# Sixteen image pairs written out without engine loops, with constant waits and a ring numbered through

**Trace summary.** One profiled execution on the slowest core, in us unless ns is written; L12 is line 12 of the kernel. 1 busy time (PEld: TensorE's weight loads), 2 busy tenths in 40 slices (PEclk: granted clock), 3 DMA queues, 4 the chain that ended last, 5 costly groups with the idle time before them and its releaser, 6 DMA issues.

```text
span 4870.2 us, 99174 instructions
## 1 busy us (share of the span) xinstructions
PE 4738.3 (97%) x29928; PEld 1485.2 (30%) x29928; DVE 3500.1 (72%) x4081; ACT 2998.9 (62%) x3553; POOL 4031.3 (83%) x1922
## 2 busy tenths in 40 slices
PE   7878999999999999999999999999999999999999
PEld 5551223232232323223232323223232322323222
DVE  3559777777777777777777777777777777777772
ACT  8864666666666656666566656666566665666665
POOL 0005998999889888998889889998889998898997
PEclk9987999999999999999999999999999999999999
DMA  9650101010110101010110101011010101101000
GB/s 267 179 151 16 31 19 41 19 41 19 31 29 22 39 21 40 20 42 21 28 32 19 41 20 41 19 31 29 20 41 19 41 21 35 25 22 27 13 13 17
DMA packets 182517, 194.68 MB, mean 40 GB/s; under 512 B 96224, under 2 KB 171328, under 8 KB 179648
## 3 DMA queue, kind: packets, MB, share of 16 engines
q1 hardware_dynamic: 181952, 187.78, 15.5%
HBM read 110.64 MB, written 49.99 MB: 33 GB/s over the span
## 4 chain that ended last, share of the span: by engine, by line
PE 91%; ACT 4%; DMA 2%; DVE 2%; issue 1%; POOL 0%; SPq 0%; POOLq 0%; DVEq 0%; ACTq 0%
PE bank L670 51%; PE ring L656 17%; PE ring L633 11%; PE bank L623 7%; PE bank L605 2%; DMA xbuf<-in_x 2%; DVE maxes L952 1%; ACT qk L737 1%; ACT values L737 1%; ACT sums L737 1%; PE ring L566 1%; PE bank L611 1%; ACT big L743 1%; PE bank L597 1%; POOL sums L547 0%
## 5 line engine op out<-in xcount | busy, mean ns | idle before, releaser
L547 POOL TENSOR_TENSOR sums<-sums,big 128x896 f32<-128x896 f32 x1792 | 3782.0, 2110 | 288.2 <-POOL sums L547 220.0
L952 DVE TENSOR_REDUCE maxes<-ring 128x2 f32<-128x896 f32 x2800 | 3037.6, 1090 | 1112.7 <-PE ring L633 1097.2
L828 ACT ACTIVATE big<-ring 128x896 f32<-128x896 f32 (+1 forms) x2800 | 2567.5, 917 | 1722.5 <-PE ring L656 1652.0
L670 PE MATMUL bank<-big,values 128*64 128x448 f32 x11200 | 2727.5, 566 | 0.0
L656 PE MATMUL ring<-qk 51*128 51x448 bf16 x5600 | 1022.4, 362 | 20.8 <-issue 18.3
L633 PE MATMUL ring<-qk 48*128 48x448 bf16 x5600 | 1009.2, 357 | 21.8 <-DVE maxes L952 19.5
L656 PEld LDWEIGHTS ring<-qk 51*128 51x128 bf16 x5600 | 268.6, 93 | 1887.3 <-issue 1617.5
L670 PEld LDWEIGHTS bank<-big,values 128*64 128x64 f32 x11200 | 556.2, 135 | 793.2 <-issue 793.0
L547 POOL TENSOR_TENSOR sums<-big 128x896 f32<-128x896 f32 x112 | 233.4, 2084 | 210.3 <-ACT big L828 206.7
L633 PEld LDWEIGHTS ring<-qk 48*128 48x128 bf16 x5600 | 331.7, 93 | 109.3 <-DVE maxes L952 42.1
L623 PE MATMUL bank<-big,ones 128*32 128x448 f32 x3136 | 361.0, 544 | 0.0
(11 more groups left out here) (82 smaller groups left out, 1160.5 us busy)
## 6 DMA issues: line engine op xcount, KB each, us to landing
xbuf<-in_x SPq DMA_DIRECT2D x18, 1568.0 KB, 11.4
big<-inverse_rows SPq DMA_DIRECT2D x224, 112.0 KB, 2.9
out<-xbuf SPq DMA_DIRECT2D x112, 224.0 KB, 2.0
xbuf<-in_x SPq DMA_DIRECT2D x98, 224.0 KB, 2.5
conv_rows<-big SPq DMA_DIRECT2D x16, 784.0 KB, 5.6
big<-conv_rows SPq DMA_DIRECT2D x15, 784.0 KB, 5.3
qk<-part_rows SPq DMA_DIRECT2D x96, 98.0 KB
sums<-sums SPq DMA_DIRECT2D x22, 413.2 KB, 4.1
```

Source lines behind the costliest of these rows:

```text
L547: nc.gpsimd.tensor_tensor(acc, sl[0] if n == 0 else acc, sl[-1], ALU.add).then_inc(pool_added, 1)
L670: m = nc.tensor.matmul(pv[CH * b:CH * b + CH, 0:CW], v[parity(p)][:, j, CH * b:CH * b + CH], probs[:, j, b, :], start=(j == 0), stop=(j == ...
L828: nc.scalar.activation(slot(j, rows), ring[2 * s % RING][0:rows, :, 0:CW], ACT.Exp).then_inc(exp_done, 1)
L952: nc.vector.tensor_reduce(maxes[0:rows, :, j, c], ring[slot][0:rows, :, 0:CW], AX, ALU.max).then_inc(reduced, 1)
```

**Starting point.**

- time, median of 3 runs: 4878.48 us (4871.59 to 4882.26)
- profiled execution: time, span: 4872.55 us, 4870.2 us
- instructions: 99174
- PE busy: 4738.3 us (97%)
- DVE busy: 3500.1 us (72%)
- ACT busy: 2998.9 us (62%)
- POOL busy: 4031.3 us (83%)
- chain of waits: PE 91%, ACT 4%, DMA 2%, DVE 2%, issue 1%
- instruction queues: 277 + 288 packets, 4.54 + 2.36 MB

**Reference program.**

```python
def _L1_conv_ref(x, Wq, bq, Wk, bk, Wv, bv, gamma):
    ...
    xf = x.reshape(b, c, n)                      # 32 x 64 x 3136
    q = jnp.einsum('oc,bcn->bon', Wq, xf) + bq[None, :, None]   # 8 rows
    k = jnp.einsum('oc,bcn->bon', Wk, xf) + bk[None, :, None]
    v = jnp.einsum('oc,bcn->bon', Wv, xf) + bv[None, :, None]
    att = jax.nn.softmax(jnp.einsum('bcn,bcm->bnm', q, k), axis=-1)
    out = jnp.einsum('bcm,bnm->bcn', v, att)
    out = out.reshape(b, c, h, w)
    return gamma[0] * out + x
```

**Modification.**

`p`, a pair of (loop register or None, number), becomes a plain number from 0 to 15, and the loops go from all engines. Every wait is then on a constant, and the carrier increments go. Slots of the ring are counted over all steps of all pairs, so the waits at steps 0 and 1 are the same as at other steps. The base of 1000 on the semaphore `reduced` goes.

```diff
         def at(p, per, c=0):
-            r, n = p
-            return n * per + c if r is None else r * (2 * per) + (n * per + c)
+            return p * per + c
...
+        def score_slot(p, s):
+            return (2 * (STEPS * p + s)) % RING
+
+        def tile_slot(p, s):
+            return (2 * (STEPS * p + s) + 1) % RING
+
+        def lead_slot(m):
+            return (2 * (m - LEAD) + 1) % RING
...
         def drive(eng, body):
-            body((None, 0), False, True)
-            with eng.Fori(0, (PAIRS - 2) // 2) as it:
-                for u in (1, 2):
-                    body((it, u), True, True)
-            body((None, PAIRS - 1), True, False)
+            for n in range(PAIRS):
+                body(n, n > 0, n < PAIRS - 1)
...
-        def wait_apart(eng, semaphore, value):
-            eng.wait_ge(semaphore, value)
-            if not isinstance(value, int):
-                eng.sem_inc(carrier[eng.engine], 1)
...
# score() on PE
-                slot = 2 * s % RING
+                slot = score_slot(p, s)
...
-                if s == 0 and is_first(p):
-                    pe.wait_ge(reduced, BASE + LEAD - 2)
-                elif s == 0:
-                    pe.wait_ge(exp_done, at(p, STEPS))
-                elif s == 1:
-                    pe.wait_ge(reduced, at(p, STEPS, BASE + LEAD - 1))
-                elif p[0] is None and p[1] == PAIRS - 1 and s - 2 + LEAD >= STEPS:
+                if p == PAIRS - 1 and s - 2 + LEAD >= STEPS:
                     pe.wait_ge(exp_done, at(p, STEPS, s - 2))
                 else:
-                    pe.wait_ge(reduced, at(p, STEPS, BASE + s - 2 + LEAD + 1))
+                    pe.wait_ge(reduced, at(p, STEPS, s - 2 + LEAD + 1))
...
# body() on PE
-                            if s == 0:
-                                pe.wait_ge(reduced, at(p, STEPS, BASE + LEAD))
+                            if s == 0 and is_first(p):
+                                pe.wait_ge(reduced, LEAD)
                             else:
-                                wait_apart(pe, exp_done, at(p, STEPS, s))
-                            tile(q, m, (2 * s + 1) % RING)
+                                pe.wait_ge(exp_done, at(p, STEPS, s))
+                            tile(q, m, tile_slot(p, s))
...
# SyncE's issue order, before: pair 0, six iterations of two pairs, pairs 13, 14 and 15
-            body((None, 0), False, True)
-            with sp.Fori(0, (PAIRS - 2) // 2 - 1) as it:
-                for u in (1, 2):
-                    body((it, u), True, True)
-            for n in (PAIRS - 3, PAIRS - 2):
-                body((None, n), True, True)
-            body((None, PAIRS - 1), True, False)
+            drive(sp, body)
```

More of the change, by code:

```diff
@@ L48 @@
 RING = 3
-BASE = 1000
 PE_FIRST = 18
@@ L249, in build @@
         out_done = [sem(f"out_done{i}") for i in range(2)]
-        carrier = {e.engine: sem(f"carrier_{n}")
-                   for n, e in (("sp", nc.sync), ("act", nc.scalar), ("pe", nc.tensor), ("dve", nc.vector))}
         CONSTS = 7
@@ L258, in at @@
         def at(p, per, c=0):
-            r, n = p
-            return n * per + c if r is None else r * (2 * per) + (n * per + c)
+            return p * per + c
         def nxt(p, d):
-            return p[0], p[1] + d
+            return p + d
         def is_first(p):
-            return p[0] is None and p[1] == 0
+            return p == 0
         def row_of(p):
-            r, n = p
-            return n if r is None else r * 2 + n
+            return p
         def parity(p):
-            return p[1] % 2
+            return p % 2
+        def score_slot(p, s):
[4 more added lines that the diff above has]
+            return (2 * (m - LEAD) + 1) % RING
         def acc_of(p, c):
-            return (p[1] + c) % 2
+            return (p + c) % 2
         def drive(eng, body):
-            body((None, 0), False, True)
-            with eng.Fori(0, (PAIRS - 2) // 2) as it:
-                for u in (1, 2):
-                    body((it, u), True, True)
-            body((None, PAIRS - 1), True, False)
+            for n in range(PAIRS):
+                body(n, n > 0, n < PAIRS - 1)
         def steps_of(prep):
             return range(STEPS if prep else STEPS + TAIL)
-        def wait_apart(eng, semaphore, value):
-            eng.wait_ge(semaphore, value)
-            if not isinstance(value, int):
-                eng.sem_inc(carrier[eng.engine], 1)
         def misc_of(p, carry, prep):
@@ L390, in conv_to_sbuf @@
             def conv_to_sbuf(p):
-                wait_apart(sp, x2_ready, at(p, CHUNKS))
+                sp.wait_ge(x2_ready, at(p, CHUNKS))
                 sp.dma_start(conv_in, conv_dram[row_of(p)]).then_inc(conv_back, 16)
@@ L399, in parts_to_dram @@
                                                     (misc_taken, taken)]):
-                    wait_apart(sp, ready, value)
+                    sp.wait_ge(ready, value)
                     dst = parts_dram[lo:hi, :, t].rearrange("c s i n -> (c s) i n")
@@ L404, in parts_from_dram @@
             def parts_from_dram(p):
-                wait_apart(sp, parts_out, at(p, 96, 96))
-                if p[0] is not None or p[1] > 1:
-                    wait_apart(sp, scores_ready, at(nxt(p, -1), STEPS))
+                sp.wait_ge(parts_out, at(p, 96, 96))
+                if p > 1:
+                    sp.wait_ge(scores_ready, at(nxt(p, -1), STEPS))
                 for b in range(2):
@@ L417, in shifts @@
                 first, n = shift_first(c), SHIFT_BLOCKS[c] - shift_first(c)
-                wait_apart(sp, misc_taken, taken)
+                sp.wait_ge(misc_taken, taken)
                 for b in range(2):
@@ L421, in shifts @@
                     sp.dma_start(dst, shift[n * b:n * b + n, :, :]).then_inc(shift_out, 16)
-                wait_apart(sp, shift_out, at(p, 32 * CHUNKS, 32 * (c + 1)))
+                sp.wait_ge(shift_out, at(p, 32 * CHUNKS, 32 * (c + 1)))
                 for b in range(2):
@@ L428, in z_to_dram @@
             def z_to_dram(p, c, taken):
-                wait_apart(sp, misc_taken, taken)
+                sp.wait_ge(misc_taken, taken)
                 if c > 0 or not is_first(p):
-                    wait_apart(sp, z_in, at(p, 16 * CHUNKS, 16 * c))
+                    sp.wait_ge(z_in, at(p, 16 * CHUNKS, 16 * c))
                 sp.dma_start(z_dram, z_raw[0:128:32, :]).then_inc(z_out, 16)
             def z_from_dram(p, c):
-                wait_apart(sp, z_out, at(p, 16 * CHUNKS, 16 * (c + 1)))
+                sp.wait_ge(z_out, at(p, 16 * CHUNKS, 16 * (c + 1)))
                 sp.dma_start(z_in4[:, :, :], z_dram.rearrange("s (p k) -> p s k", k=4)).then_inc(z_in, 16)
             def inverse_to_dram(p, c):
-                wait_apart(sp, inverted, at(p, CHUNKS, c + 1))
+                sp.wait_ge(inverted, at(p, CHUNKS, c + 1))
                 if c > 0 or not is_first(p):
-                    wait_apart(sp, inv_in, at(p, 32 * CHUNKS, 32 * c))
+                    sp.wait_ge(inv_in, at(p, 32 * CHUNKS, 32 * c))
                 sp.dma_start(inv_dram.rearrange("b (p k) -> p b k", k=4), z_sum[:, :, :]).then_inc(inv_out, 16)
             def inverse_from_dram(p, c):
-                wait_apart(sp, inv_out, at(p, 16 * CHUNKS, 16 * (c + 1)))
+                sp.wait_ge(inv_out, at(p, 16 * CHUNKS, 16 * (c + 1)))
                 if c > 0 or not is_first(p):
-                    wait_apart(sp, scaled, at(p, CHUNKS, c))
+                    sp.wait_ge(scaled, at(p, CHUNKS, c))
                 for b in range(2):
@@ L453, in store @@
                 sl = slice(c * CW, (c + 1) * CW)
-                wait_apart(sp, chunk_done, at(p, CHUNKS, c + 1))
+                sp.wait_ge(chunk_done, at(p, CHUNKS, c + 1))
                 sp.dma_start(out[row_of(p), :, sl], xbuf[:, s, sl]).then_inc(out_done[s], 16)
@@ L459, in load @@
                 sl = slice(c * CW, (c + 1) * CW)
-                r, n = p
-                k = 16 * CHUNKS
-                wait_apart(sp, out_done[s], (n // 2) * k + 16 * (c + 1) if r is None else r * k + ((n // 2) * k + 16 * (c + 1)))
+                sp.wait_ge(out_done[s], 16 * CHUNKS * (p // 2) + 16 * (c + 1))
                 sp.dma_start(xbuf[:, s, sl], x[row_of(nxt(p, 2)), :, sl]).then_inc(x_in[s], 16)
@@ L471, in body @@
                         q, c = at_load
-                        if not (p[0] is None and q[1] + 2 >= PAIRS):
+                        if q + 2 < PAIRS:
                             load(q, c)
-                    if prep and s == X2_STEPS[-1] + 2 and not (p[0] is None and p[1] + 2 >= PAIRS):
+                    if prep and s == X2_STEPS[-1] + 2 and p + 2 < PAIRS:
                         conv_to_sbuf(nxt(p, 2))
@@ L493, in _ @@
             for g in range(len(GROUPS)):
-                parts_to_dram((None, 0), g, g + 1)
+                parts_to_dram(0, g, g + 1)
             sp.wait_ge(padded, 4)
-            parts_from_dram((None, 0))
+            parts_from_dram(0)
```

(69 more changed lines are left out.)

**Estimate beforehand.** The prediction took TensorE to bound the attention stage. From 4878.5 us it took 26 us for six loop back edges and 1 us for the ring's drain, giving 4851 us, range 4839 to 4868 with 8 chances in 10.

**After the run.** Change in run time: -0.86%.

The changed kernel takes 4835.7 us (4828.91 to 4838.96, four runs) against 4876.4 us before: a ratio of 0.9914, with a 95% interval of 0.9897 to 0.9931.

A forecast was written before the change was run, and what follows sets the result against it.

The forecast's parts named there:

- The bound: Attention stage: TensorE sets the end, the chain of waits is 91% PE, a step takes 1.39 us of back-to-back matmuls.
- the term 6 x 4.4 us: TensorE's loop jumps back six times, each losing 4.4 us to idling and slow steps; without loops 26 us go.
- The ring: At pair borders step 0's score waits for the preceding exponential; numbering slots through saves 0 to 3 us over fifteen borders.
- Constant waits bring nothing by themselves: In the attention loop, the sequencer's cost of register waits and carrier increments is hidden behind matmuls, so constant waits gain nothing.
- the number of instructions would stay nearly the same: Over the whole kernel, instructions executed stay nearly as many, and straight code shouldn't starve TensorE; no time given.
- The strongest way to the other side: Straight-line code fetched late on TensorE once or twice per pair: 66 us lost, about 4918 us; slower had chance 0.05.

**Why the prediction missed, and what the time was spent on.**

The prediction said: TensorE sets the end; six back edges of its loop cost 4.4 us each, 26 us; the ring's drain at the borders is worth about 1 us; constant waits bring nothing by themselves; sum 4851 us, range 4839 to 4868. Measured were 4835.7 us.

**The main cause of the 40.7 us gained is that the engines no longer jump back.** With nothing but the loops written out, the kernel took 4838.75 us, 36.6 us less than before, where the prediction gave the loops 26. With TensorE alone looped it took 4858.4 us, 19.6 us more than with no loop, and with every engine but TensorE looped 4851.2 us, 12.4 us more. The increments had to go as well: without loops but with increments it took 4870.3 us, as told below. With four pairs in an iteration, and so two jumps in place of six, it took 4858.6 us, 15.2 us less than before; four sixths of the 36.6 us would be 24.4, and where the rest stayed is open.

**The bound was named rightly.** TensorE is busy 98% of the span after, a step takes 1.39 us in both kernels, and the time falls by what TensorE idled or ran slowly.

**The step that failed is the term 6 x 4.4 us.** It was taken from one edge. The six together cost 18.7 us idle and 12.5 us in the first four steps behind them, 31.2 us, or 5.2 each. The edge that was read had 2.81 us idle and lost 1.6 us in the four steps behind it, where the granted clock was 0.59, so 1.2 GHz for a part; the next one had 3.40 us idle and lost 2.7 us, with whole steps of 2.55 us. The profile before would have shown it.

**A second term was missing: what the loops of the other engines cost TensorE.** Where they alone are looped, ScalarE and VectorE stand idle for 1.9 and 2.3 us at their own jumps (0.5 and 0.3 us are usual), and the ring of three buffers passes 0.7 to 0.9 us of that to TensorE. Inside the loop's body steps 12, 53 and 129 took 0.1 to 0.3 us longer, 4.7 us in all; the first two do so with only the other engines looped, and not with TensorE alone looped. With the edges sized too small and this term missing, the gain came out larger than forecast.

**The ring** was given 0 to 3 us and counted as 1. Between the kernel with loops written out and the one changed in full lie 3.0 us by the medians and 3.9 by the profiles. The drain was there, but only 0.17 us at each border in written-out code, 2.6 us over fifteen, and the two sets of runs overlap. The forecast of 0 to 3 us fits.

**"Constant waits bring nothing by themselves" was not tried alone.** In the loop, steps with register waits and increments took 1.39 us, as the prediction said. In the written-out code the increments are not free: put back everywhere they brought the kernel to 4870.3 us, nearly all of the gain given back, and put back on TensorE alone, to 4871.9 us. In the profile of the latter TensorE idles for 17.0 us in stretches of 0.2 to 2.9 us, in the midst of pairs, that end 1.2 to 2.0 us after a 16 KB block of instructions has landed. Another 5.4 us are waits for VectorE, mostly behind an addition on VectorE that took over 2 us in place of 0.67; what stretched it is open. The prediction also held that the number of instructions would stay nearly the same. It fell from 99174 to 77154, on TensorE from 68122 to 60372, and 2436 more on TensorE are enough to bring the stalls. It is not their number as such: the loop ran 22.8 of TensorE's instructions a step without such a stall between its jumps, and the straight code stalls at 20.6. Without the increments each block begins to be fetched at least 230 instructions before it is needed, and with them at times only as it is needed. Why they put the fetch off is open.

**The strongest way to the other side**, straight-line code fetched late on TensorE, did not happen: the changed kernel has no idle stretch without a releaser between 660 and 4860 us. It was a real mechanism all the same. The two kernels with increments show it, at 35 and 36 us, waits for VectorE included, in place of the 66 given for it. The prediction's reason for it was off: four pairs of code became sixteen, so the code is four times as long and not ten, and its 4918 us takes off the 26 us saved as well as adding the 66.

**What the back edge is.** In the kernel before, a block of TensorE's instructions begins to be fetched only 0.0 to 0.3 us before the last matmul of an iteration ends, and the first of the next waits for it. The transfers from 1233 to 1236 us:

```profile
q14 instruction: 4, 0.03, 3.7%
q8 instruction: 1, 0.02, 2.8%
```

The q8 packet starts at 1233.71 and takes 2.8% of 16 x 3 us = 1.3 us. TensorE starts 1.7 us after it lands, and so at all six edges (1.6 to 1.9 us). The Trainium skill, "Runtime: NRT & Kernel Launch", section "Instruction fetch mechanics", says that a taken branch to a page that isn't at hand forces a fetch of it before execution goes on; the trace agrees. The same section calls the cost of crossing a 16 KiB boundary "mostly hidden". In the changed kernel the trace agrees, with 236 blocks and no stall. With an increment in each step on TensorE it does not: 17.0 us of idle time behind late blocks between 660 and 4700 us.

**What to carry to other kernels.**

A loop's back edge on the engine that sets the end costs its idle time and the slow clock behind it, here 2.7 to 3.4 us and 1.6 to 2.7 us. Read all edges of the profile, not one, and look at the engines that feed it too. Writing a loop out pays only where the blocks of straight code arrive in time, and an extra semaphore increment a step on the busiest engine can undo it: look how far ahead of its use each block begins to be fetched. An idle stretch with no releaser that parts two instructions of one operation points to code that came late.

**What the runs showed of the hardware that was not expected.**

- TensorE's code came in blocks of 256 instructions, 16 KB each, 1.0 to 1.2 us a packet in the median. After one that it had to wait for it went on 1.2 to 2.0 us later.
- 2436 increments on TensorE (4% more instructions) brought 36 us, and the spread of the runs went from 10 us in four runs to 20 us in ten. With them a block began to be fetched 0 to 285 instructions before its use, without them 230 to 303.
- VectorE's addition to `xbuf`, 0.67 us in the median, took 2.2 to 2.6 us eight times in the kernel with all increments. What stretched it was not tried.
- Idle stretches of 2.84 us (TensorE alone looped) and 2.55 us (four pairs in an iteration) were followed by no slow step, and one of 2.81 us (the kernel before) by a stretch at 1.2 GHz that cost 1.6 us; the one of 3.40 us cost 2.7 us. What decides it was not tried.
